# All five engine programs of a Macaron block put in a new order, and a 64-row matmul run over 128 rows

## The edit

The instructions of all five programs are kept and put in another order, with other ages. On VectorE a slot ran as follows (ages of the tile in brackets, work that only some slots have in square brackets): [f_dq twice], down's sum (5), maximum over blocks (2), [qT_lo, an x2 sum, qT_lo, p_lo 1], h_t (3), h_sl (3), [f_t], h_q (3), [f_q], h_s (2), h_dq high (3), [s_rsum, f_sl], h_rs (2), [x2 sum, f_am], h_dq low (3), [f_s, s_nmax, f_rs, s_mneg, s_bias], hid (1), [p_lo 0], h_am (1). It now runs: [s_bias], h_dq high (6), [qT_lo], h_rs (5), h_dq low (6), [f_am, f_s, f_rs], hid (4), [s_rsum], down's sum (7), [f_q, f_sl, f_dq twice], h_am (4), [qT_lo, s_nmax, p_lo 0], maximum over blocks (4), [x2 sum], h_t (5), [x2 sum, f_t], h_s (4), [p_lo 1, s_mneg], h_q (5), h_sl (5). Of these, hid, the sums, p_lo and s_nmax read PSUM; h_t, h_q, h_sl, h_dq, f_t, f_q, f_sl, f_dq and qT_lo have two SBUF inputs.

GpSimd's product h_xq still waits for h_rs of the same tile; behind it in the slot now stand a_own, xs_lo and the x1 sum. One iteration at each end moves from the loop to the unrolled part, so the loop has 13 rounds and had 14, and one iteration is added at the end. The first slots are emitted one by one among the preparation of the weights. In the down projection the low weights' last block is multiplied over 128 rows and no longer over the first 64.

```diff
-FIRST_IT, LAST_IT = -1, SEQS + 2
-LOOP_FROM, LOOP_TO = 3, SEQS - 1
+FIRST_IT, LAST_IT = -1, SEQS + 3
+LOOP_FROM, LOOP_TO = 4, SEQS - 2
...
-OUT_TURNS = (("down", "tile", 5), ("att0", "query", 6), ("att1", "query", 7))
-AGES = 8
+OUT_TURNS = (("att0", "query", 9), ("down", "tile", 7), ("att1", "query", 9))
+AGES = 10
...
+                if s.tile[5] is not None:
+                    n = s.tile[5]
+                    dve.wait_ge(s_done.sem, s_done.at(n + 1, pair))
+                    if pair is not None or n >= 2:
+                        dve.wait_ge(xq_done.sem, xq_done.at(n - 1, pair))
+                    v.reciprocal(h_rs[:, n % 2, :], h_s[:, n % 2, :]).then_inc(rs_done.sem, 1)
+                if s.tile[6] is not None:
+                    n = s.tile[6]
+                    dve.wait_ge(sl_done.sem, sl_done.at(n + 1, pair))
+                    dve.wait_ge(q_done.sem, q_done.at(n + 1, pair))
+                    if pair is not None or n >= 2:
+                        dve.wait_ge(hT_in[n % 2].sem, hT_in[n % 2].at(16 * (n // 2), pair))
+                    v.tensor_tensor(pairs(h_dq[:, n % 2, FF:2 * FF]), pairs(h_q[:, n % 2, :]), per_pair(h_sl[:, n % 2, :, :],
+                            FB), ALU.mult).then_inc(dl_done.sem, 1)
...
-                if s.tile[2] is not None:
-                    n = s.tile[2]
-                    dve.wait_ge(s_done.sem, s_done.at(n + 1, pair))
-                    if pair is not None or n >= 2:
-                        dve.wait_ge(xq_done.sem, xq_done.at(n - 1, pair))
-                    v.reciprocal(h_rs[:, n % 2, :], h_s[:, n % 2, :]).then_inc(rs_done.sem, 1)
...
-                if s.tile[3] is not None:
-                    n = s.tile[3]
-                    dve.wait_ge(sl_done.sem, sl_done.at(n + 1, pair))
-                    v.tensor_tensor(pairs(h_dq[:, n % 2, FF:2 * FF]), pairs(h_q[:, n % 2, :]),
-                                    per_pair(h_sl[:, n % 2, :, :], FB), ALU.mult).then_inc(dl_done.sem, 1)
...
-                    terms += [(hT[:, n % 2, FULL, :], wd_hi[:, FULL, :]), (hT[0:REST, n % 2, FULL, :], wd_lo[0:REST, FULL, :])]
+                    terms += [(hT[:, n % 2, FULL, :], wd_hi[:, FULL, :]), (hT[:, n % 2, FULL, :], wd_lo[:, FULL, :])]
```

More of the change, by code:

```diff
@@ L83, in __init__ @@
         self.afront = [None] * AGES
+        self.load = [None] * AGES
+        self.store = [None] * AGES
 def schedule():
     slots = []
-    count = dict(tile=0, query=0, front=0, afront=0)
+    count = dict(tile=0, query=0, front=0, afront=0, load=1, store=0)
     info = {"tile": [], "front": []}
@@ L115, in schedule @@
                 start(s, "afront")
+            if j == 0 and 1 <= it + 1 < SEQS:
+                start(s, "load")
+            if j == 0 and 0 <= it - 3 < SEQS:
+                start(s, "store")
             slots.append(s)
@@ L435, in w_bank @@
             return ap if to is None or len(to.shape) == 2 else ap.rearrange("p (c o) -> p c o", o=P)
-        first_front = {s.j - TILES: s for s in slots if s.it < 0 and s.j >= TILES}
-        first_slot = [s for s in slots if (s.it, s.j) == (0, 0)][0]
-        rest = slots[slots.index(first_slot) + 1:]
+        early = [s for s in slots if (-1, TILES) <= (s.it, s.j) <= (0, 0)]
+        rest = slots[slots.index(early[-1]) + 1:]
         def blocks(ap, n):
@@ L507, in emit @@
             def emit(s, pair):
-                if s.j == 0 and 1 <= s.it + 1 < SEQS:
-                    b = s.it + 1
+                if s.query[4] is not None:
+                    turn_probs(s.query[4], 0, pair)
+                if s.load[0] is not None:
+                    b = s.load[0]
                     at = b if pair is None else pair * 2 + b
                     if b >= 2:
-                        last = [n for n, (ffn, seq, t) in enumerate(info["tile"]) if (ffn, seq, t) == (1, b - 2, TILES - 1)][0]
+                        last = [n for n, (ffn, seq, t) in enumerate(info['tile']) if (ffn, seq, t) == (1, b - 2, TILES - 1)][0]
@@ L523, in emit @@
+                if s.afront[2] is not None:
+                    turn_tokens(s.afront[2], 1, pair)
+                if s.tile[2] is not None:
+                    n = s.tile[2]
                     sp.wait_ge(dl_done.sem, dl_done.at(n + 1, pair))
+                    sp.wait_ge(dh_done.sem, dh_done.at(n + 1, pair))
                     sp.sem_inc(sp_passed.sem, 1)
@@ L528, in emit @@
                     sp.dma_start_transpose(hT[:, n % 2, :, :], h_dq[:, n % 2, :]).then_inc(hT_in[n % 2].sem, 16)
[L529 to L540, removed]
+                if s.store[3] is not None:
+                    b = s.store[3]
+                    last = [n for n, (ffn, seq, t) in enumerate(info['tile']) if (ffn, seq, t) == (2, b, TILES - 1)][0]
                     at = b if pair is None else pair * 2 + b
                     sp.wait_ge(out_added.sem, out_added.at(max(turn_down[last - 1], turn_down[last]) + 1, pair))
[L543 to L547, removed]
+                    sp.dma_start(out_view[at] if pair is None else out_view[bass.ds(at, 1)].rearrange('s p t d -> (s p) t d'),
+                            x3[:, b % 2, :, :]).then_inc(stored[b % 2].sem, 16)
+                if s.afront[1] is not None:
+                    turn_tokens(s.afront[1], 0, pair)
             walk(sp, slots, emit)
@@ new lines, in emit @@
+                if s.afront[5] is not None:
+                    b = s.afront[5]
+                    pool.wait_ge(xs_hi_done.sem, xs_hi_done.at(b + 1, pair))
+                    if pair is not None or b >= 1:
+                        pool.wait_ge(aT_in.sem, aT_in.at(32 * b, pair))
+                    g.tensor_tensor(xs_lo[:, :, :], a_xs[:, :, :], xs_hi[:, :, :], ALU.subtract).then_inc(xs_lo_done.sem, 1)
+                if s.afront[8] is not None:
+                    b = s.afront[8]
+                    pool.wait_ge(a_free.sem, a_free.at(turn_sum[b] + 1, pair))
+                    pool.wait_ge(x1_own_done.sem, x1_own_done.at(TILES * (b + 1), pair))
+                    g.tensor_tensor(x1[:, b % 2, :, :], x1[:, b % 2, :, :], token_sum[:, :].unsqueeze(1).broadcast_to([P,
+                            TILES, D]), ALU.add).then_inc(x1_ready.sem, 1)
@@ L559, in emit @@
+                if s.afront[7] is not None:
+                    g.tensor_scalar(a_own[:, TILES:2 * TILES], a_shift[:, :], 1.0 / SX, 0.0, ALU.mult,
+                            ALU.add).then_inc(a_own_done.sem, 1)
                 if s.afront[4] is not None:
@@ L572, in emit @@
[L572 to L601, removed]
@@ new lines, in emit @@
+                if s.afront[9] is not None:
+                    b = s.afront[9]
+                    act.wait_ge(a_own_done.sem, a_own_done.at(2 * b + 2, pair))
+                    act.wait_ge(a_xs_done.sem, a_xs_done.at(TILES * b + 4, pair))
+                    for t in (2, 3):
+                        a_.activation(x1[:, b % 2, t, :], x1[:, b % 2, t, :], ACT.Identity, scale=a_own[:, t:t + 1],
+                                bias=a_own[:, TILES + t:TILES + t + 1]).then_inc(x1_own_done.sem, 1)
@@ L712, in emit @@
-                if s.tile[4] is not None:
-                    n = s.tile[4]
+                if s.afront[5] is not None:
+                    b = s.afront[5]
+                    last = [n for n, x in enumerate(info['tile']) if x == (1, b, 3)][0]
+                    act.wait_ge(out_added.sem, out_added.at(max(turn_down[last - 1], turn_down[last]) + 1, pair))
+                    if pair is not None or b >= 1:
+                        act.wait_ge(a_nm_done.sem, a_nm_done.at(2 * b - 0, pair))
+                    for t in (2, 3):
+                        a_.activation(a_scrap1[:, t, :], x1[:, b % 2, t, :], ACT.Copy, accum_out=a_sum[:,
+                                t:t + 1]).then_inc(a_sum_done.sem, 1)
+                    act.wait_ge(a_sum_done.sem, a_sum_done.at(TILES * b + 4, pair))
+                    if pair is not None or b >= 1:
+                        act.wait_ge(a_shift_done.sem, a_shift_done.at(b, pair))
+                    a_.activation(a_nm[:, 2:4], a_sum[:, 2:4], ACT.Copy, scale=-1.0 / D).then_inc(a_nm_done.sem, 1)
@@ L714, in emit @@
+                if s.afront[9] is not None:
+                    b = s.afront[9]
+                    act.wait_ge(a_full.sem, a_full.at(turn_sum[b] + 1, pair))
+                    if pair is not None or b >= 1:
+                        act.wait_ge(x1_ready.sem, x1_ready.at(b, pair))
+                    a_.activation(token_sum[:, :], tr_a[:, 0:D], ACT.Copy, scale=1.0 / (SP * SX)).then_inc(a_free.sem, 1)
+                if s.tile[6] is not None:
+                    n = s.tile[6]
                     act.wait_ge(xq_done.sem, xq_done.at(n + 1, pair))
@@ L718, in emit @@
+                if s.query[8] is not None:
+                    a = s.query[8]
+                    act.wait_ge(scale_done.sem, scale_done.at(a + 1, pair))
+                    if pair is not None or a >= 1:
+                        act.wait_ge(pT_in[1].sem, pT_in[1].at(16 * a, pair))
```

(139 more changed lines are left out.)

758 lines of the change are left out of this document (340 added, 418 removed).

## The computation

```python
def fp4_quant_dequant(x):                 # blocks of 16 along the last dim
    scale = jnp.maximum(jnp.max(jnp.abs(xb), -1, keepdims=True) / 6.0, 1e-12)
    idx = jnp.searchsorted(_MID, jnp.abs(xb / scale))
    return (_GRID[idx] * jnp.sign(xb / scale) * scale).reshape(shape)
def ffn(x, w_gate, w_up, w_down):         # 256 -> 704 -> 256
    h = silu(fp4_linear(x, w_gate)) * fp4_linear(x, w_up)
    return fp4_linear(h, w_down)          # fp4_linear quantizes both operands
def attn(x, Wq, bq, Wk, bk):
    q, k = x @ Wq.T + bq, x @ Wk.T + bk
    attn = softmax(q @ k.T / sqrt(256))
    attn = eye + attn
    return (attn - mean(attn, -1)) @ x
x = x + 0.5 * ffn(layernorm(x), ...)
x = x + attn(layernorm(x), ...)
x = x + 0.5 * ffn(layernorm(x), ...)
```

## Baseline

| what | value |
|---|---|
| time, median of three runs | 2368.0 us (2363.9 to 2368.68) |
| span of the profiled execution | 2372.8 us |
| TensorE busy | 2049.9 us (86%) |
| VectorE busy | 2135.3 us (90%) |
| ScalarE busy | 1752.3 us (74%) |
| GpSimd busy | 831.4 us (35%) |

### One profiled run, no edit

The page is one execution under the profiler, slowest core; times in us unless marked ns, Lnnn a source line. Parts: engine busy times, 40 slices in busy tenths (PEclk is TensorE's granted clock), DMA queues, the critical chain, the costliest instruction groups (busy, mean ns, idle before and its releaser), DMA issues.

```text
span 2372.8 us, 45698 instructions
## 1 busy us (share of the span) xinstructions
PE 2049.9 (86%) x12746; PEld 1184.7 (50%) x12746; DVE 2135.3 (90%) x3961; ACT 1752.3 (74%) x4475; POOL 831.4 (35%) x759
## 2 busy tenths in 40 slices
PE   2578998989899898989989899998999988899976
PEld 1244555555555455555555555555555545555543
DVE  5668999999899999989999999998989989999965
ACT  2477887877788787778778777877777877787752
POOL 3233333343233334324334333433433333343321
PEclk6799999999999999999999999999999999999987
DMA  1234444455454445445445444454545444454532
GB/s 55 52 74 80 97 88 99 94 98 102 91 97 87 100 92 99 96 90 99 91 90 100 93 96 96 86 104 83 105 89 98 95 87 98 88 103 97 90 68 61
DMA packets 741595, 214.23 MB, mean 90 GB/s; under 512 B 706464, under 2 KB 741152, under 8 KB 741408
## 3 DMA queue, kind: packets, MB, share of 16 engines
q1 hardware_dynamic: 741408, 212.54, 45.2%
HBM read 19.53 MB, written 16.78 MB: 15 GB/s over the span
## 4 chain that ended last, share of the span: by engine, by line
issue 60%; POOL 15%; DVE 10%; ACT 10%; PE 3%; DMA 1%; POOLq 1%; DVEq 0%; ACTq 0%; SPq 0%
POOL tile_area L612 6%; POOL x_later L618 3%; POOL f_rstd L589 2%; POOL a_rstd L564 1%; ACT a_xs L755 1%; DVE tile_area L1009 1%; ACT xs_hi L793 1%; ACT a_xs L774 1%; PE out_ps L1259 1%; PE gu_ps L1205 1%; DVE f_t L1018 1%; DVE tile_area L1111 1%; ACT L908 1%; ACT L762 1%; ACT f_xn L785 1%
## 5 line engine op out<-in xcount | busy, mean ns | idle before, releaser
L1205 PE MATMUL gu_ps<-wgu_hi,xT 128*128 128x512 f16 (+1 forms) x3072 | 929.4, 364 | 87.1 <-ACT tile_area L908 41.6
L612 POOL TENSOR_TENSOR tile_area<-tile_area,h_rs 128x704 f32<-128x704 f32 x256 | 381.9, 1492 | 1229.9 <-DVE h_rs L1060 1229.9
L1205 PE MATMUL gu_ps<-wgu_lo,xT 128*128 128x512 f16 (+1 forms) x1536 | 559.2, 364 | 0.0
L1205 PEld LDWEIGHTS gu_ps<-wgu_hi,xT 128*128 128x128 f16 x3072 | 302.5, 98 | 423.4 <-ACT tile_area L908 52.5
L1259 PE MATMUL out_ps<-wd_hi,hT 128*128 128x256 f16 x1536 | 370.2, 283 | 86.8 <-DMA hT<-h_dq 45.0
L1259 PE MATMUL out_ps<-wd_lo,hT 128*128 128x256 f16 (+1 forms) x1536 | 384.4, 284 | 0.0
L1111 DVE SCALAR_TENSOR_TENSOR tile_area<-gu_ps,gu_unit,tile_area 128x704 f32<-128x704 f32 x256 | 237.6, 928 | 53.9 <-PE gu_ps L1205 28.6
L717 ACT ACTIVATE h_y<-tile_area 128x704 bf16<-128x704 f32 x256 | 200.9, 785 | 79.5 <-POOL tile_area L612 78.1
L908 ACT ACTIVATE tile_area<-gu_ps,gu_unit 128x704 f32<-128x704 f32 x256 | 213.6, 834 | 50.8 <-PE gu_ps L1205 50.3
L1124 DVE TENSOR_REDUCE h_am<-tile_area 128x44 f32<-128x704 f32 x256 | 226.3, 884 | 6.7
L1009 DVE SCALAR_TENSOR_TENSOR tile_area<-h_y,tile_area 128x704 f32<-128x704 bf16 x256 | 226.7, 885 | 2.8 <-ACT h_y L717 2.5
(11 more groups left out here) (170 smaller groups left out, 4007.2 us busy)
## 6 DMA issues: line engine op xcount, KB each, us to landing
x<-in_L_attn_x SPq DMA_DIRECT2D x32, 512.0 KB, 4.0
out<-x_later SPq DMA_DIRECT2D x32, 512.0 KB, 3.6
hT<-h_dq SPq DMA_TRANSPOSE x256, 3.6
pT<-p SPq DMA_TRANSPOSE x128, 3.1
xT<-f_dq SPq DMA_TRANSPOSE x64, 4.3
w_raw<-in_L_ffn_w_down SPq DMA_DIRECT2D x1, 704.0 KB, 7.5
w_raw<-in_L_ffn_w_gate SPq DMA_DIRECT2D x1, 640.0 KB, 4.6
w_raw<-in_L_ffn_w_up SPq DMA_DIRECT2D x1, 640.0 KB, 5.7
```

Source lines behind the costliest of these rows:

```text
L612: g.tensor_tensor(blocks(h_xq[:, n % 2, :], FB), blocks(hid[:, n % 2, :], FB), per_block(h_rs[:, n % 2, 0:FB], FB), ALU.mult).then_inc(xq_ ...
L1205: ins = t_.matmul(dst, x, y, start=(i == 0), stop=(i == len(todo) - 1))
```

## On the chip

Run time went down by 4.6%.

The changed kernel takes 2256.2 us (median; 2254.68 to 2260.24), the kernel before, run beside it, 2365.95 us: a ratio of 0.9542, 95% interval 0.9515 to 0.9569, or 110 us less. The forecast was 2275 us, in a range of 2215 to 2340.

What follows compares the result with a forecast made beforehand. The prediction took VectorE's own work, 94% busy in the steady stretch, as the bound. 2368 less 90 us of stall gave 2278, with nothing added for idle time; it predicted 2275 us, 8 times in 10 between 2215 and 2340.

Steps and rivals of the forecast that it cites:

- The stall: VectorE's low product of h_dq waits, started, for GpSimd's instruction; starting it first saves 85 to 95 us.
- VectorE's own work sets the pace: Steady stretch: VectorE, busy 564.5 of 600 us (94%), bounds; only shortening its work or filling its idle 6% moves the end.
- The scalar-tensor-tensor forms: On VectorE, these instructions showed no stretching beside GpSimd, so moving them should neither gain nor cost.
- The 64-row matmul: TensorE's down projection: 128 rows stream the same 256 columns on an engine with room; counted as zero.
- Idle time: VectorE's idle 6% (35 us in 600) may shrink or grow with the new order; no gain added.
- The other side: Five reordered queues make VectorE wait 0.5 us more per tile, 128 us, giving 2400 us; chance of slower 0.09.

## Afterwards

### Why the prediction was right on the time and wrong in three of its steps

**The stall.** The prediction held that VectorE's low product of h_dq waits, started, for a GpSimd product beside it, and that its new place would save 85 to 95 us of VectorE's work. This was right: its mean went from 833 to 460 ns, 95.6 us in all. The excess was not spread as 0.37 us over all 256 tiles: 92 us of it lay in 61 tiles, 32 beside GpSimd's product and 29 beside its xs_lo. The main cause of the measured 110 us is this stall, with the new order of the programs that lets its absence through. Put back into the new order by one 0.36 us sum between the reciprocal and the low product, it cost 69 us by the medians (2325.0 against 2256.2) and 78 by the ratios, and made the product 746 ns long. With the stall back, all the rest of the change was worth some 30 us (ratio 0.9871).

**"VectorE's own work sets the pace", at a busy share of 94%.** This step failed as an argument: it took the saving on VectorE to reach the end one for one. With the low product alone moved in the old order, the product fell to 460 ns just the same, yet the kernel gained 15 us (ratio 0.9937): VectorE's busy time fell by 88.2 us and its idle time rose by 58.1, most of it the wait for the silu, 18.0 to 87.3 us. A busy share of 94% counts stalled time as work. In one slot with xs_lo, where 29 of the 61 long products lay before, ScalarE had 7.86 us of work in 8.08 and VectorE 5.54, so ScalarE took the stall's place. With a front's sums and two squares put behind the silu on ScalarE, the same removal was worth 0.0134 of the time and not 0.0063; with the same sums and the squares cut to 32 of 256 features, 0.0145: about 32 and 34 us against 15. It is the whole new order, in which VectorE's silu wait is gone from the list and its idle time is 213.6 us, that lets the rest through. Which of its other moves do so (GpSimd's product now ahead of xs_lo, TensorE's order, the longer distances) was not tried one by one and stays open.

**"The scalar-tensor-tensor forms showed no such stretching, so moving them should neither gain nor cost."** This step was wrong. In the trace before they had hardly stood beside a wide GpSimd instruction: 30 of the 256 h_t started in the last 0.17 us of GpSimd's x1 sum, and took 0.91 us where the others took 0.88, which was the only sign of it in h_t. After, 30 start beside xs_lo (2.13 us), as one that takes 1.78 us; the mean of all rose from 885 to 1014 ns, 33 us.

```profile
827.45 2.35 POOL L618 TENSOR_TENSOR x_later<-x_later,token_sum 128x1024 f32<-128x1024 f32 x1
829.64 0.91 DVE L1009 SCALAR_TENSOR_TENSOR tile_area<-h_y,tile_area 128x704 f32<-128x704 bf16 x1
```

**"The 64-row matmul I count as zero."** Also wrong: put back alone in the new order, it costs 11 us by the medians and 18 by the ratios; in the old order its removal brought nothing. It was judged by its columns and by the room on TensorE. Its own record (0.28 us) is as long as its neighbours'; what it costs lies in the starts, 0.21 us apart around it and 0.11 elsewhere. The Trainium skill, "TensorEngine Tiling (Array Packing)", section "Key Properties", says that changing the tiling mode drains TensorE; these starts agree.

**Idle time, counted as unchanged, and neighbours, not counted.** VectorE's idle time fell by 23.9 us, but its waits of 0.15 us and more nearly cancelled, at 5 us less. The wait for the scores went from 42.6 to 4.8 us and that for the silu from 18.0 to none; the first VectorE instruction of a loop round, which waits for nothing that the profile shows, from 39.3 us in 13 rounds to 25.6 in 12. A wait for ScalarE's p took back 45.9, where 6.3 had been, and that for gate and up 51.6, where 28.6 had been. The other 18.7 us lay in gaps under 0.15 us, and records that follow one another overlap by 26.9 us more. Both come in large part from the order on VectorE itself: an instruction directly behind the one whose result it reads began 0.03 us after that one's end, and with another between them 0.08 us before. This is read from the two traces; no run tried it alone.

**The other side.** The prediction's strongest way to a slower kernel, 0.5 us more of waiting per tile, did not come in the kernel as changed. A milder form of it did come when only the low product was moved: 58.1 us more of idle time, 0.23 us a tile.

So it was in part luck that 2275 us came near 2256. The 33 us lost at h_t and the some 46 gained between neighbours, neither of them foreseen, largely cancelled, and the change also made the room that the argument had taken for granted. What the 64-row form gave is within VectorE's figures and no further term beside them.

### What to carry to other kernels

An instruction's mean that is well above that of a twin of the same shape is worth a look at the timeline: if it ends with another engine's instruction, it is waiting inside its own busy time. Before the saved time is counted at the end, look in the same slot at the engine that comes next: when its work fills the slot too, the stall only gives way to a wait, and its program has to be put in order as well. Where VectorE and GpSimd share a tile's chain, let VectorE's instructions with two SBUF inputs start first, or stand beside no wide instruction of GpSimd's, and fill GpSimd's time with work from PSUM or of one SBUF input. On an engine that is busy throughout, put an unrelated instruction between one that writes a tile and the one that reads it.

### What was not expected of the hardware

TensorE's granted clock in the steady stretch was 0.97 before and 1.00 after. In windows of 10 us of the kernel before:

```profile
1160.00:1170.00 10.00, 9.60 (x50) 5.21 (x51) 7.85 (x15) 7.67 (x18) 1.54 (x1) 0.83 0.19 37
1200.00:1210.00 10.00, 6.50 (x31) 3.58 (x32) 6.75 (x14) 4.84 (x18) 1.50 (x2) 0.75 0.49 91
```

These are means over two levels. The clock fell where TensorE had stood idle: 1.56 us for ScalarE's rho in the first window, after which it was at 0.50, the level of 1.2 GHz, from 1161 to 1164 us; and 3.35 us at the loop's edge in the second, after which it was at 0.50 from 1206 to 1211 us. Before each fall it was at 1.00, the level of 2.4 GHz. The changed kernel has such an edge too, in the window from 1200 to 1210 us of its trace, TensorE busy 8.27 us of 10 and idle for at most 1.17 us at a time, and the clock stayed at 1.00:

```profile
1200.00:1210.00 10.00, 8.27 (x56) 5.00 (x54) 7.81 (x19) 7.24 (x21) 2.87 (x4) 1.00 0.38 73
```

The clock is not the source of the gain. With the stall put back into the new order it was 0.99 in the steady stretch and the kernel 69 us slower; with the low product alone moved in the old order, TensorE's program unchanged, it was 0.99 too and the kernel 15 us faster than before.
